# Where DVE quantises the second tile of a feed-forward step

### What is the reference?

```python
def _quant_dequant(x_flat):                      # per 128 elements
    xb = x_flat.reshape(-1, 128)
    s = jnp.max(jnp.abs(xb), axis=1, keepdims=True) / 448.0
    q = (xb / s).astype(jnp.float8_e4m3fn)
    return (q.astype(jnp.float32) * s).reshape(x_flat.shape)

x = L0_attn_x                                    # (4, 512, 512)
x = x + attention(_layernorm(x), w_qkv, w_out, q_gamma, k_gamma)   # causal, 16 heads of 32, rotary, q and k rms-normed
x = x + _quant_dequant(_layernorm(x)) @ _quant_dequant(weight).T   # weight (512, 512)
```

### What was edited?

In a feed-forward step, row maxima 1 to 6 are each followed by one of the six pieces of the first tile, as before. The second tile's pieces 0, 1, 2 and 3 stood behind row maxima 7, 8, 9 and 10, and pieces 4 and 5 behind those. Now all six stand behind row maximum 10. Nothing else is changed.

```diff
                         if quant and 1 <= u <= QC_V:
                             ffn_quant(b - 1, quant[0], u - 1)
-                        if quant and u > QC_V:
-                            ffn_quant(b - 1, quant[1], u - QC_V - 1)
                     if hg == 0 and not last:
                         ln_stats(b + 1)
                     if quant:
-                        for k in range(NS - 1 - QC_V, QC_V):
+                        for k in range(QC_V):
                             ffn_quant(b - 1, quant[1], k)
```

### Where does the old version spend its time?

The page is one execution under the profiler, slowest core; times in us unless marked ns, Lnnn a source line. Parts: engine busy times, 40 slices in busy tenths (PEclk is TensorE's granted clock), DMA queues, the critical chain, the costliest instruction groups (busy, mean ns, idle before and its releaser), DMA issues.

```text
span 510.1 us, 9118 instructions
## 1 busy us (share of the span) xinstructions
PE 469.3 (92%) x3274; PEld 348.0 (68%) x3274; DVE 397.1 (78%) x1029; ACT 223.2 (44%) x477; POOL 279.9 (55%) x197
## 2 busy tenths in 40 slices
PE   0998999999998999998999999998999989899997
PEld 0997667667666877575676867576686865458765
DVE  4899787967899687878794777878765688875783
ACT  2732366355444344443434445353433335354440
POOL 5276817583729182765918191774917259230362
PEclk9999999999999999999999999999999999999999
DMA  8716214423452221404551220404352041602002
GB/s 242 264 35 154 63 43 125 118 50 85 129 129 74 69 58 28 98 8 98 174 174 48 56 69 24 103 1 95 118 149 57 5 97 25 166 22 105 1 1 82
DMA packets 31901, 43.90 MB, mean 86 GB/s; under 512 B 7408, under 2 KB 12400, under 8 KB 31856
## 3 DMA queue, kind: packets, MB, share of 16 engines
q1 hardware_dynamic: 26048, 36.36, 26.5%
q10 hardware_dynamic: 5808, 6.95, 5.0%
HBM read 13.80 MB, written 4.19 MB: 35 GB/s over the span
## 4 chain that ended last, share of the span: by engine, by line
PE 58%; DVE 26%; issue 5%; POOL 4%; ACT 4%; DMA 2%; ACTq 1%; SPq 0%; POOLq 0%; DVEq 0%
PE sp L515 6%; DVE sp L1306 6%; PE gp L485 5%; PE pv L559 5%; PE tp L539 5%; PE gp L486 5%; PE dn L559 5%; PE gp L487 5%; PE tp L534 3%; PE tp L500 2%; ACT prob L994 2%; DVE qkT_lo L1295 2%; PE sp L425 2%; DVE ln_st L1258 2%; PE sp L427 1%
## 5 line engine op out<-in xcount | busy, mean ns | idle before, releaser
L1306 DVE CUSTOM_DVE_ANT_0 sp<-sp,mask_q 128x128 f32<-128x128 f32 (+3 forms) x256 | 121.4, 511 | 41.0 <-PE sp L515 39.5
L994 ACT ACTIVATE prob<-tp 128x512 f32<-128x512 f32 x150 | 83.1, 601 | 69.4 <-PE tp L539 66.9
L485 PE MATMUL gp<-wqkv_hi,hT_hi 128*128 128x384 f32 x248 | 87.6, 353 | 3.2 <-DVE x L1380 1.3
L1710 POOL TENSOR_TENSOR ss<-ss,half_neg 128x32 f32<-128x32 f32 (+1 forms) x17 | 87.9, 5169 | 2.0 <-DVE ss L1547 1.7
L486 PE MATMUL gp<-wqkv_lo,hT_hi 128*128 128x384 f32 x248 | 83.8, 338 | 0.0
L487 PE MATMUL gp<-wqkv_hi,hT_lo 128*128 128x384 f32 x248 | 83.5, 337 | 0.0
L515 PE MATMUL sp<-k_stack,q_stack 96*128 96x128 f32 (+3 forms) x256 | 75.1, 348 | 7.8 <-DVE rowmax L1306 7.3
L1719 POOL TENSOR_TENSOR rot<-qk,rope_c 128x512 f32<-128x512 f32 x30 | 39.0, 1321 | 63.6 <-ACT qk L969 59.7
L539 PE MATMUL tp<-q_stack,k_stack 97*128 97x384 f32 (+2 forms) x240 | 67.7, 361 | 0.0
L969 ACT COPY qk<-gp 128x256 f32<-128x256 f32 x62 | 23.3, 375 | 83.0 <-PE gp L487 80.9
L515 PEld LDWEIGHTS sp<-k_stack,q_stack 96*128 96x128 f32 x256 | 43.5, 189 | 23.6 <-DVE rowmax L1306 22.0
(11 more groups left out here) (253 smaller groups left out, 892.4 us busy)
## 6 DMA issues: line engine op xcount, KB each, us to landing
q_stack<-qkT_hi SPq DMA_DIRECT2D x128, 64.0 KB, 2.0
k_stack<-qkT_hi SPq DMA_DIRECT2D x100, 64.0 KB, 2.0
q_stack<-qkT_lo SPq DMA_DIRECT2D x64, 64.0 KB, 2.0
out<-x SPq DMA_DIRECT2D x16, 256.0 KB, 2.1
k_stack<-qkT_lo SPq DMA_DIRECT2D x48, 64.0 KB, 2.0
x<-in_L_attn_x SPq DMA_DIRECT2D x3, 1024.0 KB, 5.2
xh<-in_L_attn_x ACTq DMA_DIRECT2D x2, 1024.0 KB, 5.7
k_stack<-qkT_hi ACTq DMA_DIRECT2D x28, 64.0 KB, 2.1
```

The lines of the kernel that those rows point to most:

```text
L485: pe.matmul(dst, a_hi[:, i, :], w_hi[:, i], start=(i == 0), stop=False)
L994: act.activation(prob[:, v, :], tp[v % 2][:], ACT.Exp, scale=SM_SCALE).then_inc(s_exp, 1)
L1306: ins = dve.tensor_tensor_reduce(out=src, in0=src, in1=mask_q[:, N - w:N], scale=1.0, scalar=NEG, op0=ALU.add, op1=ALU.max, accum_out=m[:, ...
L1710: pool.tensor_tensor(dst, src, half_neg[:].to_broadcast([P, src.shape[-1]]), ALU.pow).then_inc(done, 1)
```

### How long did it take before?

| | |
|---|---|
| median of 3 runs | 512.61 us (512.3 to 513.96) |
| the profiled execution | 511.95 us, its span 510.1 us |
| PE busy | 469.3 us (92%) |
| DVE busy | 397.1 us (78%) |
| ACT busy | 223.2 us (44%) |
| POOL busy | 279.9 us (55%) |
| chain that ended last | PE 58%, DVE 26%, issue 5%, POOL 4%, ACT 4%, DMA 2% |
| row maxima (L1306, DVE) | 256 times, 121.4 us busy |
| scores (L515, PE) | 256 times, 75.1 us busy |
| TensorE clock granted | 0.999 of full |

### What was predicted before the run?

PE was taken to bound the kernel, waiting 0.84 us a feed-forward step for DVE; with 0.2 us taken off, 0.65 us by five steps gave 3.2 us, so 509.4 us, between 507.0 and 511.8.

### Faster or slower?

New time over old: 0.9943, so faster.

The changed kernel takes 510.02 us (median of 4 runs, 509.91 to 510.31), the kernel before beside it 512.73 us (median of 4). The ratio is 0.9943, with a 95% interval of 0.9928 to 0.9958: faster by 0.42% to 0.72%, by the medians 2.7 us. The two profiled executions (511.95 us before, 510.08 us after) differ by 1.9 us.

The account below looks back on a forecast made before the run.

Parts of the forecast that it names:

- The main cause: Second tile's scale on DVE, 1.01 us, read as held up by POOL's rounding; moved, it should drop about 0.8 us.
- PE's two waits: PE waits for DVE 0.19 us before scores 10, 0.65 us before the transposed maxima; both, 0.84 us together, should go.
- a ceiling from start times: Largest gain, using start times instead of idle figures: about 1.1 us a feed-forward step, kernel at 507.1 us.
- The pieces standing bare: Second tile's pieces on DVE: the scale's saved 0.8 us pays for their bare waits; tile ready no later than before.
- What is given back: Scaling of sums of squares, held until POOL's second rounding ends, only some 0.4 us sooner; 0.2 us taken off.
- 0.65 us a step: Forecast net gain per feed-forward step, after the 0.2 us taken off; by five steps 3.2 us.
- The other side: Bare waits outweigh the stall saved, DVE 0.35 us later, its later work and POOL set the step: 514.4 us; slower: 0.06.

### Why was the prediction right?

The forecast was 509.4 us between 507.0 and 511.8; the kernel takes 510.0 us. Its mechanism held; two of its sizes were off.

- **The main cause.** The kernel is 2.7 us faster because an instruction in which DVE was held up no longer stands in PE's way. This small instruction, the second tile's scale (four numbers a row), stood on DVE between row maxima while GpSimd (POOL) was rounding the first tile. It took 1.01 us and ended when the rounding did (322.03 and 322.00). Moved behind the last maximum, it starts when that rounding is over and takes 0.17 us. The prediction read it so. With nothing moved and only this instruction in a form that isn't held (0.15 us), the five feed-forward steps took 139.42 us, where the kernel before took 143.46 and the changed one 141.15. So the stall was the larger cost, and taking it away gave 4.04 us. With the pieces moved as well, and the scaling of the sums of squares (told of below) also in such a form, the steps took 138.57 us, only 0.85 us less. The Trainium skill, page "SBUF — State Buffer", section "Who interferes with whom", says that VectorE in a two-port mode and GpSimd lock each other out of a shared pair of ports for a whole instruction, that a tensor_scalar can enter such a mode if its operands allow it, and that the form which writes out its accumulator does not. By that rule the plain form can be held and the accumulating one not, and the traces agree: the plain form took 1.01 us (the scale, before) and 1.31 us (the scaling of the sums of squares, after), the accumulating form 0.15 and 0.18 us in the same places. The runs show the hold; that the ports are its reason is the page's account.
- **PE's two waits.** The prediction took PE's waits before the last scores and before the transposed maxima as 0.84 us a step, with 1.1 us as a ceiling from start times. Both waits went, and the last row maximum started at 11.47 us of the step in place of 12.80, as forecast. PE reached the transposed maxima 1.25 us sooner within the step. The idle figures were too low a reading, and the ceiling as well.
- **The pieces standing bare.** Behind the last maximum each piece waits for the one before it. The scale's saved stall was to pay for that, and the second tile to be ready no later. It is ready 0.16 us sooner.
- **What is given back: the step that was mis-sized.** The prediction named it (DVE's scaling of the sums of squares, coming earlier, is held until GpSimd's rounding of the second tile ends, and the attention's normalisation and the feed-forward sums come late for PE) and took 0.2 us a step for it, from a scaling that ends 0.4 us sooner. It took 1.31 us instead of 0.23, ended only 0.18 us sooner within the step, and PE, 1.25 us ahead, waited 1.07 us for the first sum. Of 1.25 us only 0.16 us was left there, and 0.42 us at the end of that step, where PE no longer waited for ACT's exponentials: a give-back of 0.83 us. With only this scaling in the form that isn't held, in the changed kernel, PE's wait was gone and the five steps took another 2.58 us less. So 0.65 us a step became 0.46 us on average (2.31 us by five). Too low a gain and too low a give-back partly cancelled, and so it is partly luck that the time fell within 0.6 us of the forecast.
- **The other side.** The forecast's rival had the step set by DVE's later work and GpSimd's chain, and so 514.4 us. Part of that came true: after the change the second tile's end, GpSimd's rounding and the scaling held behind it set PE's pace in this part, each 0.16 to 0.18 us sooner than before. They were not later, as the rival needed.
- **How far the move itself mattered.** With the second tile's block maximum put back between the maxima, PE reached the transposed maxima 0.44 us later, and the five steps were still 1.43 us shorter than in the changed kernel, because the tile was ready 0.29 us sooner and the hold behind it ended 0.28 us sooner. Row maxima that come sooner are worth nothing here beyond what the next wait leaves of them.

### What carries over to other kernels?

Look for a tiny instruction with a long duration that ends together with another engine's: here that was a hold, and it cost what was left of the other engine's instruction, whatever its own work. Writing it in a form that is not held brought more here (4.04 us in five steps) than moving it (2.31 us). Ask what it hits in its new place before it is moved, for here the time freed by one such hold ran into the next. A gain at one wait is worth only what the next wait leaves: time every station of the step from the step's start, in both traces, and look for the one at which the gain shrinks and for what ends the wait there.

### What did the runs show that was not expected?

- The accumulating form of tensor_scalar (with a maximum that nobody reads) took 0.15 us, and 0.08 us for the read of the accumulator, beside a rounding on GpSimd in which the plain form took 1.01 us.
- DVE's block maxima and sums of squares (tensor_reduce) ran beside GpSimd's roundings unhindered: 1.22 us for 1024 elements a row while a rounding ran, in the changed kernel at 324.25.
- With the scaling of the sums of squares in the accumulating form in the kernel before, where it had hardly been held, the kernel was 1.4 us faster by the medians, and three intervals with no changed instruction were 0.57 us shorter (91.76 us against 92.33 us). The two other kernels with an accumulating instruction, and a spare tile for it to write, had it too (91.76 and 91.73 us), the changed kernel with only the block maximum put back, which has neither, did not (92.38 us). What causes it stays open: the extra instruction and the shifted addresses were not tried apart.
- In the kernel before, in the changed one and in that with the block maximum put back, the first two row maxima start 0.47 or 0.48 us apart in the third step of batch 2, and 0.21 or 0.22 us apart in every other step from the third step of the kernel to the fifteenth. In the three kernels with the spare tile they are 0.21 or 0.22 us apart there as well, so some 0.25 us of what those gained in the five steps lies here and not in a hold. This too stays open.
